# Pair-wise projection ahead of the loop in the last attention of a two-layer block, one Trainium2 core

## The diff under test

`hT` keeps the tokens in their own order, so a pair's keys and queries need only that pair's transposes. All four pairs are projected ahead of the loop; the transposes of the last pair come between pairs 1 and 2. Keys and queries have a PSUM bank each, and the copies out of PSUM scatter them into attention order: ScalarE copies the queries, VectorE now the keys. They are kept for all tiles, in the part of `big` from column 26624 on, so the loads of the last six experts' second weights (three of eight loads) wait until all scores are made. Values are still projected in the loop, with a strided read of `hT` (`turned`) as their stationary operand. The loop keeps scores, softmax, weighing and values.

```diff
--- before.py
+++ after.py
@@ -2041,15 +2041,17 @@
             KV = GROUPS * HD
             (narrow, k_rep, w_out, eye2, pT_b) = carve(saw, [DK * (D + 2 * KV), DK * D, DK * D, LAT, 4 * P])
             narrow, k_rep, w_out = (t.rearrange("p (k n) -> p k n", k=DK) for t in (narrow, k_rep, w_out))
-            (qm, kT, v, p_a, p_b, pT_a) = carve(work, [8 * P, 8 * P, 8 * P, 4 * P, 4 * P, 4 * P])
-            qm = qm.rearrange("p (m j a q) -> p m j a q", m=DK, j=2 * SPT, a=2)
-            kT = kT.rearrange("p (i m n) -> p i m n", i=2, m=DK)
+            (unused, v, p_a, p_b, pT_a) = carve(work, [16 * P, 8 * P, 4 * P, 4 * P, 4 * P])
+            qm, kT = carve(big[:, 26624:], [DK * 2 * TOK, DK * TOK])
+            qm = qm.rearrange("p (m s a b) -> p m s a b", m=DK, s=SEQ, a=2)
+            kT = kT.rearrange("p (m s b) -> p m s b", m=DK, s=SEQ)
             v = v.rearrange("p (i x n) -> p i x n", i=2, n=2 * HD)
             probs, probsT = [p_a, p_b], [pT_a, pT_b]
             flat = xw[:].rearrange("p i k n -> p (i k n)")
             staged = flat.rearrange("p (c n) -> p c n", c=TILES)
             oT = flat.rearrange("p (m n) -> p m n", m=DK)
             hT = qT[:]
+            turned = hT.rearrange("p k (b s) -> p k s b", s=SEQ)
             tiny = sb(f"{L}_tiny", [P, 2 + 2 + 2 * TILES])
             q_scale, row_parity, second, both = carve(tiny[:], [2, 2, TILES, TILES])
             row_max, row_sum, inv_sum = (t[:, 0:4 * HPG] for t in softmax_rows)
@@ -2069,8 +2071,8 @@
             pv_done, oT_ready = shared_as("pv_done", TILES), shared_as("oT_ready", TILES)
             out_done, x_done = shared_as("out_done", TILES), shared_as("x_done", TILES)
 
-            V_BANK, QK_BANK, PV_BANK = 4, 5, 6
-            bank_qk = bank[:, QK_BANK, :].rearrange("p (m n) -> p m n", m=DK)
+            V_BANK, K_BANK, Q_BANK, PV_BANK = 4, 5, 6, 6
+            bank_k, bank_q = (bank[:, i, :].rearrange("p (m n) -> p m n", m=DK) for i in (K_BANK, Q_BANK))
             bank_v = bank[:, V_BANK, 0:2 * KV].rearrange("p (x d) -> p x d", d=HD)
             bank_s = bank[:, 0:4, 0:P].rearrange("p r (a k) -> p r a k", k=SEQ)
             bank_pv = bank[:, PV_BANK:PV_BANK + 2, 0:P].rearrange("p s (m j q) -> p s m j q", m=DK, j=2)
@@ -2137,31 +2139,31 @@
                     eng.tensor_scalar(both[:, at], second[:, at], -1.0, None, ALU.mult).then_inc(third_rstd, 1)
 
             def pe(eng):
-                for i in range(PAIRS):
+
+                def transposes(i):
                     eng.wait_ge(hN_ready, since(hN_ready) + 2 * i + 2)
                     for c in range(2):
                         for k in range(DK):
-                            at = (c * DK + k) * P
+                            at = (k * 2 + c) * P
                             t = eng.transpose(bank[:, i, at:at + P], staged[:, 2 * i + c, k * P:(k + 1) * P], ident)
                     t.then_inc(nT_done, 1)
-                eng.wait_ge(spread, SPREAD)
 
                 def keys(p):
+                    eng.wait_ge(hT_ready, since(hT_ready) + p + 1)
+                    if p > 0:
+                        eng.wait_ge(kT_ready, since(kT_ready) + p)
+                    for m in range(DK):
+                        for k in range(DK):
+                            t = eng.matmul(bank_k[:, m], k_rep[:, k, m * P:(m + 1) * P],
+                                           hT[:, k, 2 * p * P:(2 * p + 2) * P], start=k == 0, stop=k == DK - 1)
+                    t.then_inc(k_done, 1)
+
+                def queries(p):
                     if p > 0:
                         eng.wait_ge(qm_ready, since(qm_ready) + p)
-                    else:
-                        eng.wait_ge(hT_ready, since(hT_ready) + PAIRS)
                     for m in range(DK):
                         for k in range(DK):
-                            t = eng.matmul(bank_qk[:, m], k_rep[:, k, m * P:(m + 1) * P],
-                                           hT[:, k, 2 * p * P:(2 * p + 2) * P], start=k == 0, stop=k == DK - 1)
-                    t.then_inc(k_done, 1)
-
-                def queries(p):
-                    eng.wait_ge(kT_ready, since(kT_ready) + p + 1)
-                    for m in range(DK):
-                        for k in range(DK):
-                            t = eng.matmul(bank_qk[:, m], narrow[:, k, m * P:(m + 1) * P],
+                            t = eng.matmul(bank_q[:, m], narrow[:, k, m * P:(m + 1) * P],
                                            hT[:, k, 2 * p * P:(2 * p + 2) * P], start=k == 0, stop=k == DK - 1)
                     t.then_inc(q_done, 1)
 
@@ -2173,18 +2175,17 @@
                             for s in range(2):
                                 for par in range(2):
                                     g = 2 * s + par
-                                    at = n * P + (2 * s + jh) * SEQ
                                     t = eng.matmul(bank[g * SEQ:(g + 1) * SEQ, V_BANK, jh * KV:(jh + 1) * KV],
-                                                   hT[:, k, at:at + SEQ], narrow[:, k, D + KV:D + 2 * KV],
+                                                   turned[:, k, n * SPT + 2 * s + jh], narrow[:, k, D + KV:D + 2 * KV],
                                                    start=k == 0, stop=k == DK - 1, skip_group_check=True)
                     t.then_inc(v_done, 1)
 
                 def scores(n):
-                    p, first = n // 2, (n % 2) * SPT
-                    eng.wait_ge(qm_ready, since(qm_ready) + p + 1)
-                    eng.wait_ge(kT_ready, since(kT_ready) + p + 1)
                     if n > 0:
                         eng.wait_ge(shifted_ready, since(shifted_ready) + n)
+                    else:
+                        eng.wait_ge(qm_ready, since(qm_ready) + PAIRS)
+                        eng.wait_ge(kT_ready, since(kT_ready) + PAIRS)
                     for r in range(HPG):
                         own_rows = slice(r * SEQ, (r + 1) * SEQ)
                         for s in range(2):
@@ -2195,10 +2196,10 @@
                         for s in range(2):
                             for r in range(HPG):
                                 own_rows = slice(r * SEQ, (r + 1) * SEQ)
-                                j = first + 2 * s + a % 2
+                                j = n * SPT + 2 * s + a % 2
                                 t = eng.matmul(bank[s * LAT:(s + 1) * LAT, r, a * SEQ:(a + 1) * SEQ],
-                                               qm[own_rows, a // 2, j].rearrange("p a q -> p (a q)"),
-                                               kT[own_rows, p % 2, a // 2, j * SEQ:(j + 1) * SEQ],
+                                               qm[own_rows, a // 2, j].rearrange("p a b -> p (a b)"),
+                                               kT[own_rows, a // 2, j],
                                                start=False, stop=True, skip_group_check=True)
                     t.then_inc(scores_done, 1)
 
@@ -2218,18 +2219,21 @@
                                                start=True, stop=True, skip_group_check=True)
                     t.then_inc(pv_done, 1)
 
-                for t in range(-2, TILES + 2):
-                    p, odd = t // 2, t % 2
-                    if 0 <= t < TILES:
+                for i in range(PAIRS - 1):
+                    transposes(i)
+                eng.wait_ge(spread, SPREAD)
+                for p in range(PAIRS):
+                    keys(p)
+                    queries(p)
+                    if p == 1:
+                        transposes(PAIRS - 1)
+                values(0)
+                for t in range(TILES + 2):
+                    if t < TILES:
                         scores(t)
                     if t >= 2:
                         weigh(t - 2)
-                    if 0 <= p + 1 < PAIRS:
-                        if odd:
-                            queries(p + 1)
-                        else:
-                            keys(p + 1)
-                    if 0 <= t + 1 < TILES:
+                    if t + 1 < TILES:
                         values(t + 1)
 
                 eng.wait_ge(oT_ready, since(oT_ready) + TILES)
@@ -2266,30 +2270,20 @@
 
             def act(eng):
                 setup_ready(eng, L)
-                for i in range(PAIRS):
+
+                def features_out(i):
                     eng.wait_ge(nT_done, since(nT_done) + i + 1)
                     for k in range(DK):
-                        t = eng.activation(
-                            hT[:, k].rearrange("p (s b) -> p b s", b=SEQS)[:, i * 8:(i + 1) * 8]
-                            .rearrange("p (c b) s -> p c b s", c=2),
-                            bank[:, i, :].rearrange("p (c k b s) -> p c k b s", c=2, k=DK, b=SPT)[:, :, k],
-                            ACT.Identity, scale=col(f"{L}_ln1_w", k), bias=col(f"{L}_ln1_b", k))
+                        t = eng.activation(hT[:, k, 2 * i * P:(2 * i + 2) * P],
+                                           bank[:, i, 2 * k * P:(2 * k + 2) * P], ACT.Identity,
```

(72 more changed lines are left out.)

## What the kernel has to compute

```python
def _L1_ffn_ref(hidden_states, ...):          # hidden_states: S, B, H
    ln1 = _layernorm(hidden_states, ln1_weight, ln1_bias)
    qkv = jnp.einsum('sbh,oh->sbo', ln1, qkv_weight)
    q = qkv[..., :q_sz].reshape(S_, B_, NUM_HEADS, HEAD_DIM)
    k = qkv[..., q_sz:q_sz + kv_sz].reshape(S_, B_, NUM_KV_HEADS, HEAD_DIM)
    v = qkv[..., q_sz + kv_sz:].reshape(S_, B_, NUM_KV_HEADS, HEAD_DIM)
    k = jnp.repeat(k, rep, axis=2)
    v = jnp.repeat(v, rep, axis=2)
    scores = jnp.einsum('qbhd,kbhd->bhqk', q, k) * scale
    scores = jnp.where(causal, scores, jnp.asarray(-1e+30, dtype))
    attn = jax.nn.softmax(scores, axis=-1)
    attn_out = jnp.einsum('bhqk,kbhd->qbhd', attn, v).reshape(S_, B_, H_)
    proj_out = jnp.einsum('sbh,oh->sbo', attn_out, proj_weight)
    hidden_after_attn = hidden_states + proj_out
    ...                                        # layer norm, router, top 2 of 16 experts
```

## Baseline

| What | Value |
|---|---|
| Time, median of 3 runs | 1211.85 us (1211.34 to 1219.3) |
| The profiled execution's own time, and its span | 1215.03 us, 1213.4 us |
| Granted TensorE clock over the span | 0.924 of full |
| Busy over the span: TensorE, VectorE, ScalarE, GpSimd | 87%, 52%, 38%, 19% |
| 976.0 to 992.0 us, norm and transposes: PE, DVE, ACT busy; clock | 8.44, 7.62, 6.05 us; 0.71 |
| 992.0 to 1006.7 us, first projections | 12.55, 1.38, 4.39 us; 0.69 |
| 1006.7 to 1022.0 us, loop | 11.41, 7.26, 3.61 us; 0.78 |
| 1022.0 to 1038.0 us, loop | 13.33, 10.88, 7.73 us; 0.92 |
| 1038.0 to 1055.5 us, end of the loop | 8.70, 9.60, 6.68 us; 0.70 |

### One profiled run, no edit

How to read it: one execution, slowest core, us unless ns; L and a number is a source line. 1 busy time by engine, 2 the same in 40 slices (tenths; PEclk the granted TensorE clock), 3 DMA queues, 4 the chain that set the end, 5 groups by cost and what they waited for, 6 DMA issues and landing times.

```text
span 1213.4 us, 33086 instructions
## 1 busy us (share of the span) xinstructions
PE 1056.7 (87%) x13752; PEld 826.7 (68%) x13753; DVE 629.1 (52%) x1294; ACT 466.9 (38%) x1348; POOL 235.6 (19%) x513
## 2 busy tenths in 40 slices
PE   7999999987988789998799999998999968634993
PEld 5777777766767566666477777777788746524993
DVE  3677777645676623232377777764434345542441
ACT  2555555555665401111265555553223223330110
POOL 1211111130222120000132111110000020043544
PEclk9999999998997869999799999999999968766997
DMA  7111111089302211012521111114300043002222
GB/s 203 38 38 44 37 37 38 27 205 374 100 3 72 54 48 35 26 35 60 189 59 36 46 36 38 37 28 146 135 2 2 2 158 122 4 17 83 47 48 26
DMA packets 56474, 82.75 MB, mean 68 GB/s; under 512 B 9476, under 2 KB 38047, under 8 KB 56048
## 3 DMA queue, kind: packets, MB, share of 16 engines
q1 hardware_dynamic: 49760, 69.20, 18.8%
q0 software_dynamic: 6576, 11.54, 3.9%
HBM read 69.19 MB, written 13.44 MB: 68 GB/s over the span
## 4 chain that ended last, share of the span: by engine, by line
PE 77%; DVE 7%; issue 6%; POOL 3%; ACT 3%; DMA 3%; DVEq 0%; POOLq 0%; SPq 0%; ACTq 0%
PE bank L404 10%; PE bank L416 9%; PE bank L440 5%; PE bank L1824 5%; PE bank L1534 5%; PE bank L1552 4%; PE bank L476 4%; PE bank L430 3%; PE bank L2556 3%; PE bank L471 3%; PE bank L2567 2%; PE bank L1829 2%; PE bank L1882 2%; PE bank L963 1%; PE bank L371 1%
## 5 line engine op out<-in xcount | busy, mean ns | idle before, releaser
L549 ACT ACTIVATE big<-bank,softmax_max 128x257 f32<-128x257 f32 x256 | 120.2, 482 | 110.6 <-DVE softmax_max L632 110.6
L404 PE MATMUL bank<-big,xw 128*128 128x256 f32 x512 | 141.2, 400 | 0.5 <-DMA big<-in_ctxT 0.5
L416 PE MATMUL bank<-xw,big 128*128 128x256 f32 x512 | 121.4, 380 | 0.0
L638 DVE COPY big<-bank 128x512 f32<-128x512 f32 x128 | 88.4, 691 | 50.7 <-PE bank L440 50.7
L404 PEld LDWEIGHTS bank<-big,xw 128*128 128x128 f32 x512 | 89.5, 194 | 32.3 <-issue 24.0
L416 PEld LDWEIGHTS bank<-xw,big 128*128 128x128 f32 x512 | 93.0, 191 | 11.0
L325 POOL TENSOR_TENSOR big<-big,consts 128x32 f32<-128x32 f32 x64 | 18.5, 289 | 361.7 <-DVE big L653 361.7
L440 PE MATMUL bank<-consts,big 128*128 128x128 f32 x512 | 80.4, 280 | 1.4 <-DVE big L638 1.2
L653 DVE TENSOR_TENSOR big<-big,softmax_inverse 128x1028 f32<-128x1028 f32 x64 | 78.7, 1229 | 2.2
L632 DVE TENSOR_REDUCE softmax_max<-bank 128x4 f32<-128x1028 f32 x64 | 78.0, 1218 | 2.1 <-PE bank L430 2.1
L440 PEld LDWEIGHTS bank<-consts,big 128*128 128x128 f32 x512 | 58.5, 140 | 28.2 <-DVE big L638 20.8
(11 more groups left out here) (325 smaller groups left out, 1993.0 us busy)
## 6 DMA issues: line engine op xcount, KB each, us to landing
big<-in_ctxT SPq DMA_DIRECT2D x64, 257.0 KB, 2.8
big<-in_L_ffn_w SPq DMA_DIRECT2D x16, 1024.0 KB, 17.7
big<-in_L_ffn_w1T SPq DMA_DIRECT2D x8, 1024.0 KB, 12.9
big<-in_L_ffn_w2T SPq DMA_DIRECT2D x8, 1024.0 KB, 12.3
work<-row_slots SPq DMA_DIRECT2D x16, 162.5 KB, 2.4
row_slots<-zeros POOLq DMA_DIRECT2D x2, 1280.0 KB, 18.9
big<-in_L_attn_Wkv SPq DMA_DIRECT2D x1, 2048.0 KB, 11.4
scratch_in<-zeros POOLq DMA_DIRECT2D x2, 960.0 KB, 8.5
```

The source lines that it names most:

```text
L404: t = eng.matmul(bank_k[:, m], wk[:, k, m * P:(m + 1) * P], ctxT[b % 2][:, k, 0:2 * P], start=k == 0, stop=k == DK - 1)
L416: t = eng.matmul(bank_v[:, c], ctxT[b % 2][:, k, c * P:(c + 1) * P], wv[:, k], start=k == 0, stop=k == DK - 1)
L549: t = eng.activation(probs[b % 2][:, r], bank_s[:, r], ACT.Exp, bias=neg_max[:, b % 2, r:r + 1], accum_out=row_sum[:, b % 2, r:r + 1])
L638: eng.tensor_copy(probsT[:, c], bank_pT).then_inc(pT_ready, 1)
```

## A guess before measuring

Without projections, VectorE's own 3.8 us was taken to bound each loop step in place of TensorE's program order. 12 us from the loop less 4 for the later start made 8 us net: 1204 us, range 1196 to 1212.

## On the chip

About level: a run takes 0.38% less time than it did.

| | Before | After |
|---|---|---|
| Median, 20 runs each | 1213.81 us (1209.21 to 1219.49) | 1208.76 us (1203.3 to 1212.59) |
| Ratio of the times | | 0.9962, 95% interval 0.9946 to 0.9978 |
| Span of the profiled execution | 1213.4 us | 1207.3 us |
| TensorE, VectorE, ScalarE busy | 1056.7, 629.1, 466.9 us | 1054.1, 633.4, 466.6 us |

The change makes the kernel about 5 us faster: 4.6 us by the ratio (0.38% of 1213.8), 5.1 us by the medians. The engines do as much as before: only the order moved.

The account below looks back on a forecast made before the run.

Parts of the forecast that it names:

- The start: Before the last layer's attention loop: projections moved ahead of the scores make the first maximum come later, taken as 4 us.
- The branch of the high clock: Projections ahead of the loop: eight groups at 2.0 us end near 1002.5, first maximum at about 1005, 2 us later.
- the term of 4 us: Later start of the loop, a mixture nearer the high clock, between 2 us later and 14 us later at the low clock.
- The loop: Attention loop without projections: seven steps and short issue gaps take 30 to 33 us, not 42.7, giving back 10 to 13.
- VectorE's bound: In the loop without projections, VectorE's own 3.8 us bound each step, at 3.9 to 4.3 us.
- The delayed loads: Weight loads made to wait for the scores: they belong to the last experts, long after the loop; no cost was counted.
- the very sum forecast: Whole kernel: 12 us from the loop less 4 for the later start, 8 us net.
- The way to the other side: Projections ahead of the loop: low clock through all eight groups, start 14 us later, loop gives only 10: 1216 us.

Follow-up runs that it names:

- second comparison: The changed kernel, unaltered, run and profiled again beside the kernel before on the same chip: median 1203.74 us against 1210.3, ratio 0.9945.

## Afterwards

### Why the gain came out smaller than forecast

The measured gain is about 5 us (ratio 0.9962, 0.9946 to 0.9978), and its cause is that the projections fill a wait. TensorE used to stand idle 3.95 us for the last tile's norm and to make the first group after it at the low clock, 3.75 us; now it projects the first pairs there at 1.89 to 1.99 us a group, and the loop is free of them. With the projections all ahead of the loop, but behind the last pair's copy, the kernel took 1217.5 us against 1203.7 of the changed one on the same chip and 1210.3 of the kernel before: the same short loop (31.1 us), but a start that was 9.3 us longer.

Two steps of the forecast failed, the loop's and the delayed loads'. Point by point:

- **The start.** The prediction had eight groups at 2.0 us and the first maximum at about 1005 if the clock stayed high, and took 4 us of delay as a mixture. The first maximum came at 1004.92; counted from the first transpose it was 2.7 us later than before (mean of two profiles each). The branch of the high clock was right and the term of 4 us too large. The Trainium skill, page "TensorE: Matmul & The Clock Gate", section "HAM oscillation — how this bites in real kernels", says that idle gaps between bursts of matmuls bring the low clock back. The trace agrees: 3.75 us for the group behind the hole of 3.95 us, 1.89 where the hole is filled.
- **The loop, a step that failed.** It was to give back 10 to 13 us, 12 in the sum, because without projections VectorE's own 3.8 us would bound a step, at 3.9 to 4.3 us. It gave 11.4 in the first pair of profiles and 10.9 in the mean of two (41.6 to 30.7), but the size came out in part by luck. Some 4 us of it come from something that the prediction did not count, the later loads: in the kernel before with only these loads moved behind the scores or behind the router, the loop took 36.6 and 37.8 us in place of 41.6. Of these, 3.7 us are in the loop's first two steps (8.1 us in place of 11.8, the same in two profiles each); the rest is no more than the 2.3 us by which two profiles of the kernel before differ. With the loads in the same place in both kernels, taking the projections out shortened the loop by 5.9 us (36.6 to 30.7) and 7.5 us (37.8 to 30.3), not by 12. And VectorE's bound held at the high clock only: 3.69 us from 1007.61 to 1011.30, and 3.93 us for a later step of the second profile, at a granted clock of 0.91. From 1012 on the granted clock of the first profile was 0.50, the steps took 4.5 to 5.9 us, and VectorE was idle 0.8 to 2.1 us in each. The clock fell at about 1011.4, after pauses of TensorE of which the longest was 1.22 us. Over the whole loop the mean granted clock was 0.56 to 0.77 in the four kernels and profiles without projections in the loop, and 0.88 to 0.94 in the four with them: part of what the emptier loop won, it gave back in clock. That the thinner work is what brought the clock down is likely from this, but no run tested it alone.
- **The delayed loads, the other step that failed.** The prediction set them at nothing, since they are needed only by the last experts. They are not free where they land. They run in the last tile's weighing, and there TensorE stopped for 3.56 and 4.86 us in two profiles of the changed kernel, 1.04 to 1.05 us before. From the last maximum to the output projection it took 12.4 us in the mean in place of 9.3: 3.1 us given back. With the same loads behind the router logits the stop was 0.56 us, the part 8.6 us, and the median fell from 1203.7 to 1200.3 us (ratio to before 0.9928, 8.7 us faster). With them behind the scores in the kernel before, the stop was 4.06 us. What is shown is that these loads make the stop long. They also stopped holding up the loop's front, so that moved behind the scores alone, without the projections, they came to nothing in all: ratio 0.9999 (0.9982 to 1.0016).
- **What stops TensorE** is, by the timing in the traces, its own instructions coming late. The stops fall where the profile shows no semaphore waited for, at nearly the same matmul in each kernel. The eight profiles have 37 such stops in this stage, 0.16 to 4.86 us long, and each one ends 2.2 to 2.7 us after a 16 KB packet of one instruction queue (q8) has started. In 32 of the 33 shorter ones the packet had started 0.5 to 2.4 us before the stop, and in one, of 2.32 us, just as it began. In the four long ones, all under the weight loads in the loop's tail, it started 1.1 to 2.3 us after the stop had begun. The packet itself takes 1.0 to 1.1 us in the long ones, 0.9 to 1.5 elsewhere in the stage. So under the loads the packet starts late; whether it waits in the DMA engines or is asked for late stays open. The Trainium skill, page "Runtime: NRT & Kernel Launch", section "Instruction fetch mechanics", says that the sequencer refills its instruction memory in blocks of 16 KiB over its own DMA queue, and that crossing a block boundary is mostly hidden. The size agrees with the trace (0.02 MB a packet); "mostly hidden" does not hold for this stage of small matmuls: up to 2.3 us a stop without the delayed loads, 3.6 to 4.9 under them.
- **The baseline.** The prediction read the stage of before from one profile, 127.3 us from the first transpose to the first expert matmul. A second gave 122.7. Against the first, the changed kernel's 119.2 gives 8.1 us, the very sum forecast, which is luck; against the mean of two, 125.0 to 119.6, it is 5.4 us, which is what the medians bear out (5.1, and 6.6 in the second comparison). The terms of these 5.4: 10.9 from the loop, less 2.7 for the later start, less 3.1 for the stop, 0.3 from what follows.
- **The way to the other side** was that the clock stays low through all eight groups, 1216 us. It did not happen in the changed kernel. A time like it came where the projections waited for the last pair, 1217.5 us, but by another path: only two groups ran slower there, and the start was late because the wait was not filled.

Taken apart: moving the last loads behind the scores, alone, changes nothing, as a loop shorter by 5.0 us meets a tail longer by 2.8 and a start longer by 1.0 (36.6, 12.1 and 20.7 us against 41.6, 9.3 and 19.6 in the mean). So the change's gain is that of the projections: 4.6 and 6.6 us with the loads behind the scores, and 4.8 us with the loads behind the router in both kernels (ratios 0.9968 and 0.9928).

### What to carry to other kernels

Work that is moved out of a loop is gained only as far as it lands where its engine was waiting: find that wait first, and start the work when the first of its inputs is there, not the last. Look at the granted clock of the emptied loop as well: with less for TensorE to do it can run at the lower one. A buffer that is borrowed from a later load moves that load: look at what runs where the load then falls, and place it under a stretch in which TensorE has little to do. Read a stage that matters from two profiles before a sum of a few microseconds is built on it.

### What the runs showed of the hardware

- TensorE stops between its matmuls with nothing to wait for, up to 2.3 us, and 3.6 to 4.9 us in the loop's tail when bulk loads keep all 16 DMA engines busy. In 37 of 37 stops it went on 2.2 to 2.7 us after a 16 KB packet of instructions had started. The loads did not always make a long stop: those that ran into the loop's front in the kernel before went with stops of 1.38 and 1.47 us, where the kernels without them there had none. Four profiles had the last loads in the loop's tail, and all four had a stop of 3.56 to 4.86 us there; the four others had at most 1.05 us there.
- A loop with less work for TensorE can run at the lower clock: mean granted clock 0.56 to 0.77 without the projections, 0.88 to 0.94 with them. The same step of scores, weighing and values took 4.5 to 5.0 us at 0.50 and 3.93 at 0.91, without a stop in it.
- Scattered writes and reads took longer: ScalarE's copy of 512 query elements took 1.02 us (rows of two, 2.04 us) where the copy in order took 0.63 (1.27 for two), VectorE's scattered key copy 1.04 us where ScalarE's in order took 0.60, and 32 value matmuls with a strided stationary operand 0.98 us where they took 0.65, both at the high clock. Two rows of the kernel after, a query copy and a key copy:

```profile
989.27 2.04 ACT L2285 ACTIVATE big<-bank,L1f_tiny 128x512 f32<-128x512 f32 x2 [2.50 <-PE bank L2166]
990.93 1.04 DVE L2377 COPY big<-bank 128x512 f32<-128x512 f32 x1 [1.31 <-PE bank L2157]
```
